# LoRA products of 32 rows in four partition blocks, and the own rows' transposes behind them

### Which function is being tuned?

```python
def ffn(x, W, A, B, magnitude):                  # W 512x512, A 32x512, B 512x32
    eff_W = W + B @ A
    column_norm = sqrt(sum(eff_W * eff_W, axis=1))
    return (x @ W.T + (x @ A.T) @ B.T) / column_norm * magnitude
x = x + 0.5 * ffn(layernorm(x), ...)
x = x + attention(layernorm(x), ...)
x = x + 0.5 * ffn(layernorm(x), ...)
```

### What does the change do?

The LoRA factors come in two transfers: A laid out as four blocks of 32 partitions, one for each part k, and B^T in the first 32 partitions. ScalarE copies B^T to the second and third block, GpSimd to the fourth. Each of the four products then contracts 32 rows of its own block, without zero padding. The own rows' transposes stand behind all four products, not between the second and the third, and ScalarE's copy to xT stands ahead of the four squares, not between the second and the third.

```diff
-        lora_sb = sb("lora_sb", [P, 2, HID])
+        lora_a = sb("lora_a", [P, P])
+        lora_b = sb("lora_b", [P, HID])
...
-            pe.wait_ge(lora_in, 16)
-            pe.wait_ge(lora_padded, 2)
+            pe.wait_ge(lora_in, 32)
+            pe.wait_ge(lora_spread, 3)
             for k in range(KT):
-                if k == KT // 2:
-                    pe.wait_ge(x_in[OWN], 16)
-                    turn_norm(0, OWN)
-                pe.matmul(lora_bank[k][:, :], lora_sb[:, 0, k * P:(k + 1) * P], lora_sb[:, 1, :], start=True, stop=True)\
+                block_k = slice(k * R, (k + 1) * R)
+                pe.matmul(lora_bank[k][:, :], lora_a[block_k, :], lora_b[block_k, :], start=True, stop=True)\
                   .then_inc(lora_made, 1)
+            pe.wait_ge(x_in[OWN], 16)
+            turn_norm(0, OWN)
             ffn(0, OWN, (0, 1, 2))
             turn_norm(0, PAST)
             sum_squares()
...
-            act.dma_start(lora_sb[0:R, :, :], lora).then_inc(lora_in, 16)
+            act.dma_start(lora_b[0:R, :], lora_b_in).then_inc(lora_in, 16)
+            act.dma_start(lora_a[:, :], lora_a_in).then_inc(lora_in, 16)
             act.preload_act_table_set("natural_log_exp_and_others")
+            act.wait_ge(lora_in, 32)
+            for k in (1, 2):
+                act.activation(lora_b[k * R:(k + 1) * R, :], lora_b[0:R, :], ACT.Copy).then_inc(lora_spread, 1)
             find_rstd(0, OWN)
             for k in range(KT):
-                if k == KT // 2:
+                if k == 0:
                     copy_norm(0, OWN)
                 if k == KT - 1:
                     find_rstd(0, PAST)
                 act.wait_ge(eff_made, k + 1)
                 act.activation(effsq[k], effT[:, k, :], ACT.Square).then_inc(squared, 1)
...
-            dve.memset(lora_sb[R:2 * R, :, :], 0.0).then_inc(lora_padded, 1)
...
-            pool.memset(lora_sb[2 * R:P, :, :], 0.0).then_inc(lora_padded, 1)
+            pool.wait_ge(lora_in, 32)
+            pool.tensor_copy(lora_b[3 * R:4 * R, :], lora_b[0:R, :]).then_inc(lora_spread, 1)
+            pool.wait_ge(lora_spread, 3)
...
-        "lora": np.stack([np.asarray(L0_ffn_lora_A), np.asarray(L0_ffn_lora_B).T], axis=1),
+        "lora_a": np.asarray(L0_ffn_lora_A).reshape(R, KT, P).transpose(1, 0, 2).reshape(P, P),
+        "lora_b": np.asarray(L0_ffn_lora_B).T,
```

More of the change, by code:

```diff
@@ L69, with layer_program @@
 WARM_UP = 11
-def layer_program(nc, x_past, x_own, wq, wkv, wo, fwT, lora, mag, consts, out):
+def layer_program(nc, x_past, x_own, wq, wkv, wo, fwT, lora_a_in, lora_b_in, mag, consts, out):
     ctx = ExitStack()
@@ L167, in layer_program @@
             sem("tables_in"), sem("lora_in"), sem("mag_in"), sems("fw_in", KT))
-        lora_padded, squares_added, eps_set, eff_scaled, out_copied = (
-            sem(s) for s in ("lora_padded", "squares_added", "eps_set", "eff_scaled", "out_copied"))
+        lora_spread, squares_added, eps_set, eff_scaled, out_copied = (
+            sem(s) for s in ("lora_spread", "squares_added", "eps_set", "eff_scaled", "out_copied"))
         eff_summed, col_summed, eff_centred = sem("eff_summed"), sem("col_summed"), sem("eff_centred")
```

### What does the profiler show before the change?

The page is one execution under the profiler, slowest core; times in us unless marked ns, Lnnn a source line. Parts: engine busy times, 40 slices in busy tenths (PEclk is TensorE's granted clock), DMA queues, the critical chain, the costliest instruction groups (busy, mean ns, idle before and its releaser), DMA issues.

```text
span 150.3 us, 2584 instructions; the slowest of 8 cores (149.5 to 150.3 us)
## 1 busy us (share of the span) xinstructions
PE 145.1 (97%) x716; PEld 107.8 (72%) x716; DVE 101.7 (68%) x322; ACT 98.3 (65%) x345; POOL 81.7 (54%) x83
## 2 busy tenths in 40 slices
PE   7999979999999999999999999999999999999992
PEld 7744336668578678957877887689768987776971
DVE  2375776354989598597969927991898497257832
ACT  3165232579966976997696779677967788763130
POOL 3033300363677785877777666665677568576100
PEclk9999999999999999999999999999999999999999
DMA  4999999488970595198079629304300520000002
GB/s 106 225 183 227 295 356 349 198 222 288 282 322 7 198 297 207 35 338 323 9 218 225 259 96 301 161 4 140 144 0 0 185 98 0 0 0 2 4 0 70
DMA packets 4958, 23.96 MB, mean 159 GB/s; under 512 B 560, under 2 KB 816, under 8 KB 2896
## 3 DMA queue, kind: packets, MB, share of 16 engines
q1 hardware_dynamic: 4896, 23.66, 50.5%
q10 hardware_dynamic: 48, 0.13, 0.3%
HBM read 23.53 MB, written 0.26 MB: 158 GB/s over the span
## 4 chain that ended last, share of the span: by engine, by line
PE 91%; DVE 5%; issue 1%; ACT 1%; POOL 0%; DVEq 0%; POOLq 0%
PE bank L342 18%; PE bank L327 17%; PE bank L444 5%; PE bank L483 5%; PE bank L410 5%; PE bank L479 5%; PE bank L363 4%; PE bank L365 4%; PE bank L295 4%; PE bank L469 3%; PE bank L306 3%; PE bank L524 2%; PE bank L283 2%; PE bank L392 2%; PE bank L417 2%; PE bank L459 1%
## 5 line engine op out<-in xcount | busy, mean ns | idle before, releaser
L1017 POOL TENSOR_TENSOR wo_lo<-wo_raw,wo_hi 128x512 fp32r<-128x512 f32 x32 | 40.4, 1276 | 11.8 <-ACT wo_hi L556 11.6
L327 PE MATMUL bank<-wq_raw,xT 128*128 128x512 f32 x64 | 30.2, 596 | 0.2
L342 PE MATMUL bank<-wkv_raw,xT 128*128 128x256 f32 x128 | 30.1, 379 | 0.0
L342 PEld LDWEIGHTS bank<-wkv_raw,xT 128*128 128x128 f32 x128 | 23.5, 190 | 3.2 <-issue 0.5
L556 ACT ACTIVATE wo_hi<-wo_raw 128x512 fp32r<-128x512 f32 x32 | 20.3, 639 | 0.0
L907 DVE CUSTOM_DVE_ANT_0 sc<-bank,cst 128x128 f32<-128x128 f32 x32 | 7.4, 287 | 18.0 <-PE bank L410 18.0
L995 POOL TENSOR_TENSOR rc_q<-rc_q,rs_q 128x512 f32<-128x512 f32 x8 | 12.9, 1607 | 11.6 <-DVE rs_q L825 11.6
L327 PEld LDWEIGHTS bank<-wq_raw,xT 128*128 128x128 f32 x64 | 11.0, 190 | 8.9 <-issue 8.5
L692 ACT ACTIVATE sc<-sc,scmin 128x128 f32<-128x128 f32 x32 | 12.5, 403 | 1.7 <-DVE scmin L907 1.7
L363 PE MATMUL bank<-wo_hi,o_r 128*128 128x512 f32 x28 | 13.5, 483 | 0.0
L604 ACT ACTIVATE es_q<-bank,nmax_q 128x128 f32<-128x128 f32 x32 | 11.3, 370 | 1.3 <-DVE rs_q L825 1.3
(11 more groups left out here) (125 smaller groups left out, 323.3 us busy)
## 6 DMA issues: line engine op xcount, KB each, us to landing
wq_raw<-wq_dram SPq DMA_DIRECT2D x8, 1024.0 KB, 10.3
wo_raw<-wo_dram SPq DMA_DIRECT2D x8, 1024.0 KB, 6.7
wkv_raw<-wkv_dram SPq DMA_DIRECT2D x8, 512.0 KB, 7.8
effT<-fwT_dram SPq DMA_DIRECT2D x4, 256.0 KB, 6.4
cst<-consts_dram SPq DMA_DIRECT2D x1, 512.0 KB, 15.1
x_ident<-x_own_dram SPq DMA_DIRECT2D x1, 320.0 KB, 4.4
x_ident<-x_past_dram SPq DMA_DIRECT2D x1, 256.0 KB, 7.4
mT<-mag_dram SPq DMA_DIRECT2D x1, 256.0 KB, 9.7
```

What stands on the lines that cost most here:

```text
L327: mm = pe.matmul(q_bank[:, :], xT[:, k, OWN, :], wq_raw[u % QBUF][:, k, :], start=first, stop=last)
L342: mm = pe.matmul(kv_made_in[:, t, :, :], xT[:, k, t, :], wkv_raw[u % KVBUF][:, k, :], start=k == 0, stop=k == KT - 1)
L1017: pool.tensor_tensor(wo_lo[g % OBUF][:, h, :], wo_raw[g % 2][:, h, :], wo_hi[g % OBUF][:, h, :].bitcast(F32), ALU.subtract).then_inc(wo_lo ...
```

### How fast was the old version?

| | before |
|---|---|
| time, median of 3 runs | 152.99 us (152.44 to 153.82) |
| the profiled execution's own time | 152.39 us |
| its span, slowest core (all cores) | 150.3 us (149.5 to 150.3) |
| TensorE matmul busy | 145.1 us, 97% of the span |
| VectorE, ScalarE, GpSimd busy | 101.7, 98.3, 81.7 us |
| granted TensorE clock, 40 slices | 9 tenths or more in each |
| chain that ended last, by engine | TensorE 91%, VectorE 5%, issue 1%, ScalarE 1% |

### Did it help?

The edit cost 2.2% of the run time.

| | before | after |
|---|---|---|
| time, median of 6 runs | 152.72 us (151.91 to 153.82) | 156.24 us (155.97 to 156.39) |
| ratio of the times, 95% interval | | 1.0223 [1.0175, 1.027] |
| span of the profiled execution, slowest core | 150.3 us | 154.4 us |
| spans of all cores | 149.5 to 150.3 us | 152.8 to 154.4 us |
| TensorE busy | 97% | 94% |

In a few executions, of the kernel before too, two cores of one die ran at a mean clock near 0.83 and took some 20 us more; the ratios here and the times of the experiments leave these out, and with them single executions with one die over 1% longer than the other, or over 1.5% above the fastest of their kernel.

What follows compares the result with a forecast made beforehand. The prediction took the path through warm-up, LoRA products, squares and sum_squares as the bound: sum_squares starts some 1.4 us later, of which 1.1 us reaches the end, giving 154.1 us, range 152.7 to 155.9.

Steps and rivals of the forecast that it cites:

- the products start near 6.4 us: LoRA products: start near 6.4 instead of 6.07 us, behind a landing near 5.06 and two ScalarE copies of some 0.63 each.
- passes take 0.64 us early and 0.43 later: TensorE's LoRA products: a pass takes 0.64 us early, 0.43 later, by the steps of the weight loads.
- five pass times of eight, 2.6 us: LoRA products: different row blocks overlap, one product's two passes do not; 2.6 us, ending near 9.0.
- Square 1 ends 4.9 us behind the products' start: ScalarE's squares: transposes end at 9.4, xT's copy at 10.0, two squares near 11.3, against 9.83 us.
- sum_squares slips by 1.4 us in all: Product behind the squares, ahead of feed-forward part four: starts some 1.4 us later; xT ready 0.3 earlier buys nothing.
- a gain over 1% has no source: Whole kernel: even with all four products fully overlapped, about 153.1 us; faster by over 1% given 0.05.
- a shift there reaches the end: From sum_squares to the q projection at 20.65 us all is serial; most of the shift reaches the end, 1.1 us.
- the likeliest case: Whole kernel: 1.1 us of the shift reaches the end, 154.1 us; no change within 1%, chance 0.56.
- The strongest other side named: LoRA products: row blocks run one after the other, eight passes 3.9 us; 155.7 us; slower by over 1% given 0.39.

### Why was the prediction wrong?

The main cause of the 3.5 us lost: the products now wait for a second transfer and for two copies on chip, start 2 us later, and leave TensorE idle for 1.7 to 2.7 us behind its warm-up. That gap costs its clock. On four cores of the profiled execution the clock had come up before the gap and was at half again by the feed-forward; on the other four it had not come up yet, and did so only behind 17 us. The first three parts of the feed-forward then take 4.95 to 5.49 us (5.49 on the slowest core), where they took 2.69. With seven more warm-up products in the gap, and nothing else changed, the ratio to the kernel before fell from 1.0223 to 1.0093, so the clock is about 2.0 us of the loss. The rest, about 1.4 us, goes with the late start, as the spans say: with the copies also waiting for B's transfer alone, and 14 warm-up products, the start came at 6.8 to 7.2 us on seven cores and the ratio was 1.0051.

The spans tell the two terms apart, core by core:

| kernel, core | products start | feed-forward pass | span | span - start |
|---|---|---|---|---|
| the kernel before, 3 | 5.54 us | 0.43 us | 149.5 us | 144.0 us |
| copies waiting for B's transfer alone, 0 | 6.90 us | 0.43 us | 150.7 us | 143.8 us |
| 18 warm-up products, 3 | 7.98 us | 0.43 us | 151.7 us | 143.7 us |
| the changed kernel, 5 | 7.87 us | 0.86 us | 154.4 us | 146.5 us |

At the full clock a microsecond of late start is nearly a microsecond of span, whatever the products look like; at half clock the same start costs 2.8 us more. The three cores at full clock are ones that waited for little else. Over all cores of the profiled executions of these three kernels the difference runs from 143.7 to 144.6 us, and is 145.1 on the one core whose products ran at half throughout; over the cores of the changed kernel it runs from 145.0 to 146.5.

Point by point:

- Predicted: the products start near 6.4 us, 0.3 later than before. Measured: 7.87 us. This step failed by size. I took the landing time of the one transfer of before (3.9 us) for the second of two; A took 5.1 to 5.4 us on the eight cores, which is nearly all of the error. ScalarE's two copies behind it took 0.64 us each, as reckoned. And the core read (6.07 in the chain of waits, 5.86 in the timeline) was among the latest of the kernel before: its eight cores began the products at 4.9 to 5.9 us. Whether A's place in the queue or its 128 short rows made it late was not tried.
- Predicted: TensorE's clock is not mentioned, and passes take 0.64 us early and 0.43 later. This is the step that was missing and the largest term. The rows held the hint: a warm-up ahead of the products, and passes that grew faster during the first products (2.31 us for four passes on the core read, 1.72 on a core whose clock was up). A gap behind a warm-up had to be priced as a lost clock. A gap of that kind, put into the kernel before by one more wait, cost six of eight cores 1.5 to 2.6 us by the clock, on top of the later start.
- Predicted: products in different row blocks, each on its own 32 rows, overlap, five pass times of eight, 2.6 us. The overlap is there, and larger: eight passes take 1.14 us at the full clock (before: twice 1.72 us for the same). The Trainium skill, "TensorEngine Tiling (Array Packing)", section "Key Properties", says that different tiles can load weights and multiply in parallel; the trace agrees, 1.14 against 3.44 us.
- Predicted: with transposes and copy ahead of the squares, Square 1 ends 4.9 us behind the products' start, and sum_squares slips by 1.4 us in all. Wrong: in the changed kernel sum_squares ended 4.1 us later (18.80 against 14.67 us), by the late start and the clock. With 18 warm-up products and so at the full clock, Square 1 ended 3.4 us behind the start (11.42 - 7.98), in the kernel before 3.3 (8.88 - 5.54, core 3), and sum_squares followed the start by 7.05 against 7.1 us. The faster products pay for the new order and no more. All four products end together at 1.14 us, so VectorE begins the first part of effT 1.2 us behind the start, where it began 1.14 us behind it in the kernel before, whose first product was ready on its own. From there on the squares, GpSimd's two additions of 1.28 us and VectorE's are the chain, and no faster product shortens them.
- Predicted: a gain over 1% has no source, and a shift there reaches the end. No run here was faster than the kernel before, and the shift reached the end: span minus start is the same within 0.3 us at the full clock in the table above. The direction was right, but the likeliest case, 1.1 us or 0.7% slower, was too small by the clock's part and more.
- The strongest other side named was a slip of 2.7 us, to 155.7 us, because the row blocks run one after the other. A loss of about that size came, but from another cause: the row blocks overlapped.

### What carries over to other kernels?

Where a kernel warms TensorE up, whatever is put between the warm-up and the first real product has two prices: the delay itself, and the clock that a gap can take, which is paid by all that runs until it comes back. Gate the first product by the earliest landing that will do, let copies on chip wait only for what they read, and where a gap remains, warm up for longer: here seven more warm-up products gave back about 2.0 of 3.5 us. A warm-up that was long enough while real products followed at once was too short on half of the cores once they didn't. And before a product is made shorter, look whether the chain behind it waits for the end of all products or only for the first.

### What did the runs show of the hardware?

- The gaps with which the clock was lost were short: 1.8 to 2.7 us behind the warm-up on the four cores where it had come up, 1.93 us ahead of the feed-forward. On the other four cores of the changed kernel a gap of 1.7 to 1.9 us came before the clock had risen, and it rose only behind 17 us. Length alone does not decide it: with the longer warm-up one core idled from 6.63 to 8.76 us and kept the full clock, and some cores of the changed kernel in other executions kept it as well (spans of 151.4 to 151.7 us at a mean clock of 1.0). So the loss differs from core to core and from execution to execution; in every execution of the changed kernel the slowest of the eight cores had it (spans of 154.1 to 154.8 us).
- The granted-clock column read 1.00 on four cores whose passes took as long as on a core at 0.50.
- A ScalarE copy of 32 x 512 float32 takes 0.64 us, about as long as a Square of 128 x 512 (0.63): here a quarter of the partitions saved no time.
